# Rotary projections: a shifted-partition rotation in place of a second projection, wider copies, and a new order of the side work

### What is the reference?

```python
h = (emb[x] @ W + b) * sqrt(512)                      # 2 x 1024 x 512
y = layernorm(h)
q, k, v = split(y @ W_qkv.T + b_qkv, heads=16, each=32)
rot = concat(-x[..., 16:], x[..., :16])               # per head, for q and k
q = q * cos + rot(q) * sin
k = k * cos + rot(k) * sin
attn = softmax(causal(q @ k.T / sqrt(32)))
h = h + (attn @ v) @ W_out.T + b_out
h = h + shared_expert(layernorm(h)) + top3_of_7_experts(layernorm(h))
```

### Which lines change?

The second projection and its weights go. The columns of the folded weights of q and k are reordered from (head, dimension) to (dimension, head), so that the 16 rows to be swapped in each head become two blocks of 64 partitions; VectorE multiplies the one projection with the cosines, and each block of 64 partitions with the sines into the other block. ScalarE makes two copies of the high part, and one DMA per head brings all three parts at once, in place of one copy on ScalarE and two DMAs per head. The stacked operands alternate by unit, not by batch; batches are now the outer loop. The first two projections of a unit are made two units ahead and sent a unit ahead. The reciprocal of the sums is taken on a 128 x 16 tile that a DMA gathers; it goes out to DRAM and is spread back. Value copies and the copies of the sums are all on ScalarE; in the opening, two of the low parts are on VectorE.

```diff
 def beside(n):
-            out = spread(n, scores_of(0, 0), 0.02, 0.30) + [(0.36, ("maxima", n, 0))]
-            for p, (start, split) in enumerate(((0.0, 0.1), (0.12, 0.22), (0.35, 0.45), (0.55, 0.65))):
-                out += [(start, ("proj", n + 1, p)), (split, ("split", n + 1, p))]
-                out += [(split + 0.02 * (h + 1), ("top", n + 1, (p, h))) for h in range(HPG)]
-            out += spread(n + 1, scores_of(1, 0), 0.42, 0.66) + spread(n + 1, scores_of(1, 1), 0.66, 0.88)
+            last = n + 2 == UNITS
+            out = spread(n, scores_of(0, 0), 0.02, 0.27) + [(0.33, ("maxima", n, 0))]
+            if n == 0:
+                ends, at = (0.40, 0.64, 0.88), ((0.0, 0.08), (0.06, 0.16), (0.25, 0.35), (0.42, 0.52))
+            else:
+                ends, at = (0.27, 0.58, 0.88), (None, None, (0.16, 0.26), (0.48, 0.58))
+                out += [(0.01, ("send", n + 1, p)) for p in range(2)]
+            if last:
+                ends = (0.25, 0.50, 0.74)
+                out += spread(n + 1, scores_of(0, 0), 0.78, 0.94) + [(0.97, ("maxima", n + 1, 0))]
+                out += [(0.80, ("out_load", n, 0))]
+            for p in range(PROJ):
+                if at[p]:
+                    out += [(at[p][0], ("proj", n + 1, p)), (at[p][1], ("split", n + 1, p)),
+                            (at[p][1], ("send", n + 1, p))]
+            if not last:
+                for p, (start, split) in enumerate(((0.64, 0.74), (0.78, 0.87))):
+                    out += [(start, ("proj", n + 2, p)), (split, ("split", n + 2, p))]
+            out += spread(n + 1, scores_of(1, 0), *ends[0:2]) + spread(n + 1, scores_of(1, 1), *ends[1:3])
+        def normalise(n, Q):
+            out = [[] for _ in range(16)]
+            for at, what in ((0, "gather"), (9, "rec"), (11, "spread"), (15, "scale")):
+                out[at].append(("norm", n, (Q, what)))
 SyncE
-                    sp.wait_ge(hi_ok, place["split", n, p])
-                    send(hi, 1 if j == 0 else 2)
-                    sp.wait_ge(lo_ok, place["split", n, p])
-                    send(lo, 2 if j == 0 else 1)
+                        if n >= 2:
+                            sp.wait_ge(ex, (n - 1) * NH + ST)
+                        lo_done(sp, n, what)
+                        sp.wait_ge(hi_ok, 2 * place["split", n, what])
                         for h in range(HPG):
+                            dst = q3t[0:KS, u, k, h, :] if j == 0 else k3t[0:KS, u, h, k * QB:(k + 1) * QB]
+                            sp.dma_start(dst.bitcast(F32), src[h:P:HPG, :, :]).then_inc(stacked[what][u], 16)
+                        if what == "gather":
+                            sp.dma_start(few[:, :], sums[0:P:DK, o % 2, :].rearrange("h (q c) -> h q c", q=DK)
+                        elif what == "rec":
+                            sp.dma_start(t["recs"][o].rearrange("(p c) -> p c", p=P), few[:, :]).then_inc(rec_out, 16)
+                        elif what == "spread":
+                            src = t["recs"][o].rearrange("(h n) -> h n", n=QB).unsqueeze(1).broadcast_to([HPG, DK, QB])
+                            sp.dma_start(sums[:, o % 2, :], src).then_inc(rec_in[o % 2], 16)
 TensorE, project
-                    for i, w in enumerate((wq, wr)):
-                        free(("proj", n, p), i)
-                        products(pe, ring_bank(("proj", n, p), i)[:, :],
-                                 [(w[:, 0, cols], rs[:, 0, at]), (w[:, 0, cols], rs[:, 1, at]),
-                                  (w[:, 1, cols], rs[:, 0, at])]).then_inc(turned, 1)
+                    free(("proj", n, p))
+                    products(pe, ring_bank(("proj", n, p))[:, :],
+                             [(wq[:, 0, cols], rs[:, 0, at]), (wq[:, 0, cols], rs[:, 1, at]),
+                              (wq[:, 1, cols], rs[:, 0, at])]).then_inc(turned, 1)
 ScalarE
+                        for dst in (high, copy):
+                            act.activation(dst.bitcast(F32R), rows, ACT.Copy).then_inc(hi_ok, 1)
-                    elif kind == "top":
-                        act.activation(dst, rc[h * DK:(h + 1) * DK, p % 2, :], ACT.Copy).then_inc(top_ok, 1)
 VectorE
-                        for i, dst in enumerate((rc, rn)):
-                            dve.tensor_tensor(dst[:, u, :], ring_bank((kind, n, p), i)[:, :],
-                                              cs[:, i, k * QB:(k + 1) * QB], ALU.mult).then_inc(rotated, 1)
+                        dve.tensor_tensor(rows, out[:, :], cs[:, 0, at], ALU.mult).then_inc(rotated, 1)
+                        for a in range(2):
+                            here, there = (slice(i * P // 2, (i + 1) * P // 2) for i in (a, 1 - a))
+                            dve.tensor_tensor(sines[there, :], out[here, :], cs[here, 1, at], ALU.mult
+                                              ).then_inc(rotated, 1)
-                        dve.reciprocal(sums[:, r * w:(r + 1) * w], sums[:, r * w:(r + 1) * w]).then_inc(rec_ok, 1)
+                        dve.reciprocal(few[:, :], few[:, :]).then_inc(rec_ok, 1)
```

More of the change, by code:

```diff
@@ L50, in phase_a @@
 def phase_a(nc, t, keep):
-    ident, rt, rs, wq, wr, w2 = (keep[n] for n in ("ident", "rt", "rs", "wq", "wr", "w2"))
+    ident, rt, rs, wq, w2 = (keep[n] for n in ("ident", "rt", "rs", "wq", "w2"))
     with ExitStack() as ctx:
@@ L215, in _ @@
                 root_of(GT - 1)
[L216 to L224, removed]
+                pool.wait_ge(rstd_ok, GT)
             @block.tensor
@@ L535, in phase_b @@
         e = [pair[:, 0, :, :], pair[:, 1, :, :], keep["e_room"]]
[L536 to L539, removed]
+        pvs = sb("pvs", [P, 2, QB], F32)
+        sums = sb("sums", [P, 2, QB], F32)
+        few = sb("few", [P, HPG * QB // P], F32)
+        rot = [keep["turned"], sb("rot", [P, 3, QB], F32)[:, :, :]]
         set_ = sem("set")
@@ L546, in phase_b @@
         hi_ok = sem("hi_ok")
-        top_ok = sem("top_ok")
         lo_ok = sem("lo_ok")
-        stacked = [[[sem(f"stacked{j}{k}{b}") for b in range(BATCH)] for k in range(2)] for j in range(2)]
+        lo_dve = sem("lo_dve")
+        stacked = [[sem(f"stacked{p}{u}") for u in range(2)] for p in range(2 * NQ)]
         v_ps = sem("v_ps")
         v_act = sem("v_act")
-        v_dve = sem("v_dve")
         smax = sem("smax")
@@ L564, in phase_b @@
         sum_out = sem("sum_out")
+        few_in = sem("few_in")
         rec_ok = sem("rec_ok")
+        rec_out = sem("rec_out")
+        rec_in = [sem(f"rec_in{u}") for u in range(2)]
         norm = sem("norm")
@@ L572, in phase_b @@
         rt, w2 = keep["rt"][0:EMBX, :, :], keep["w2"]
-        wh, wl = ([q3t[:, 0, r, c, :] for c in range(DC)] for r in range(2))
+        wh, wl = ([rs[:, r, c * D:(c + 1) * D] for c in range(DC)] for r in range(2))
         order = [*range(TPB), *range(TPB + SPB, TILES), *range(TPB, TPB + SPB)]
@@ L586, in phase_b @@
         nhalf, gb = small[:, 18:19], small[:, 19:19 + EXPERTS]
-        FIRST_SPLIT = 10
+        FIRST_SPLIT = TILES - 4
+        LO_DVE = 2
         held = sem("held")
@@ L660, in beside @@
         def beside(n):
-            out = spread(n, scores_of(0, 0), 0.02, 0.30) + [(0.36, ("maxima", n, 0))]
             if n + 1 == UNITS:
-                out += [(0.0, ("out_load", n, 0))] + [(0.12 + 0.06 * c, ("out_w", n, c)) for c in range(DC)]
+                out = [(0.01 + 0.02 * c, ("out_w", n, c)) for c in range(DC)]
                 for k, i in enumerate(range(-3, BEATS)):
                     own = beat(i)
-                    out += [(0.40 + 0.085 * (k + j / len(own)), step) for j, step in enumerate(own)]
+                    out += [(0.04 + 0.115 * (k + j / len(own)), step) for j, step in enumerate(own)]
@@ L676, in beside @@
+            out += [(ends[2] + 0.005, ("combine", n + 1, 0)), (ends[2] + 0.04, ("maxima", n + 1, 1))]
             return sorted(out, key=lambda step: step[0])
         def opening():
[L681 to L687, removed]
+            value = iter(range(TILES))
@@ L688, in opening @@
+            out = [("proj", 0, 0), ("proj", 0, 1), ("split", 0, 0), ("send", 0, 0)]
+            out += [("value", 0, next(value)) for _ in range(2)]
+            out += [("proj", 0, 2), ("split", 0, 1), ("send", 0, 1), ("proj", 0, 3)]
+            out += [("value", 0, next(value)) for _ in range(2)]
+            out += [("split", 0, 2), ("send", 0, 2)]
+            out += [("value", 0, next(value)) for _ in range(2)]
+            out += [("split", 0, 3), ("send", 0, 3)]
             out += [("value", 0, next(value)) for _ in range(2)]
@@ L723, in attend @@
                             assert not parts
-                            parts = [("norm", behind[0], (blocks[behind[1]][0], r)) for r in range(RECS)]
+                            parts.extend(normalise(behind[0], blocks[behind[1]][0]))
                     if parts:
-                        out.append(parts.pop(0))
-            assert not ready and not parts
+                        out += parts.pop(0)
+            assert not ready
```

(107 more changed lines are left out.)

117 lines of the change are left out of this document (50 added, 67 removed).

### Where does the old version spend its time?

One profiled execution on the slowest core, in us unless ns is written; L12 is line 12 of the kernel. 1 busy time (PEld: TensorE's weight loads), 2 busy tenths in 40 slices (PEclk: granted clock), 3 DMA queues, 4 the chain that ended last, 5 costly groups with the idle time before them and its releaser, 6 DMA issues.

```text
span 1220.4 us, 19756 instructions
## 1 busy us (share of the span) xinstructions
PE 1155.3 (95%) x6136; PEld 817.1 (67%) x6136; DVE 603.6 (49%) x1322; ACT 533.9 (44%) x969; POOL 380.0 (31%) x376
## 2 busy tenths in 40 slices
PE   5788999999999999998999999999999999999995
PEld 4554544444445445776788888888888888888883
DVE  4586777787777772554763464222332224222221
ACT  4357676676776765342212353222422224222221
POOL 7222333333333311211077113232232233232221
PEclk9899999999999999998999999999999999999998
DMA  5022121121211211422143668333353233333332
GB/s 166 18 70 53 27 62 35 36 52 40 49 45 27 62 45 44 173 105 78 53 143 84 212 220 276 57 57 67 76 138 66 53 57 66 53 61 62 53 61 27
DMA packets 53260, 95.38 MB, mean 78 GB/s; under 512 B 11080, under 2 KB 11336, under 8 KB 53016
## 3 DMA queue, kind: packets, MB, share of 16 engines
q1 hardware_dynamic: 36696, 60.78, 16.1%
q0 software_dynamic: 14144, 28.99, 13.3%
q10 hardware_dynamic: 2304, 4.20, 1.3%
HBM read 49.62 MB, written 27.37 MB: 63 GB/s over the span
## 4 chain that ended last, share of the span: by engine, by line
PE 51%; DVE 1%; DMA 0%; ACT 0%; issue 0%; POOL 0%; ACTq 0%; POOLq 0%; DVEq 0%
PE e_ps_g L46 16%; PE e_ps_u L46 15%; PE e_ps_y L46 15%; PE e_ps_h L1631 3%; PE e_ps_x L1594 2%; DMA out<-shared,e_pairs 0%; POOL out L1555 0%; DVE e_hs L1736 0%; ACT L1290 0%; DVE r_eqt L1317 0%; DVE r_gts L1319 0%; DVE r_eq L1316 0%; DVE r_gt L1315 0%; DVE r_rank L1320 0%; DVE e_xl L1708 0%
## 5 line engine op out<-in xcount | busy, mean ns | idle before, releaser
L1555 POOL DMA_INDIRECT out<-shared,e_pairs x54 | 86.8, 1608 | 336.9 <-ACT shared L1652 308.4
L46 PE MATMUL e_ps_g<-W,e_xh 128*128 (+1 forms) x560 | 180.9, 404 | 2.3 <-DVE e_xl L1708 2.3
L46 PE MATMUL e_ps_y<-W,e_hh 128*128 (+1 forms) x560 | 178.3, 399 | 1.8 <-DVE e_hl L1744 1.8
L46 PE MATMUL e_ps_u<-W,e_xh 128*128 (+1 forms) x560 | 172.5, 389 | 0.0
L1736 DVE TENSOR_TENSOR e_hs<-e_ps_u,e_sg 128x512 f32<-128x512 f32 x70 | 48.4, 691 | 230.9 <-PE e_ps_u L46 230.7
L938 PEld LDWEIGHTS b_sc_t<-W 97*128 97x128 f32 x384 | 69.0, 190 | 138.1 <-ACT b_e L1056 74.2
L938 PE MATMUL b_sc_t<-W 97*128 97x512 f32 (+3 forms) x384 | 146.6, 408 | 7.9 <-ACT b_e L1056 5.8
L1056 ACT ACTIVATE b_e<-b_sc_t 128x512 f32<-128x512 f32 (+3 forms) x256 | 120.1, 485 | 76.4 <-PE b_sc_t L938 73.6
L1121 DVE CUSTOM_DVE_ANT_0 b_ring<-b_ring,mask_q 128x128 f32<-128x128 f32 (+3 forms) x256 | 118.8, 516 | 34.1 <-PE b_ring L918 33.3
L46 PEld LDWEIGHTS e_ps_u<-W,e_xh 128*128 128x128 f32 x560 | 105.1, 188 | 22.0 <-issue 0.3
L918 PE MATMUL b_ring<-W 96*128 96x512 f32 (+3 forms) x384 | 114.2, 354 | 2.0 <-DVE b_mx L1118 0.9
(11 more groups left out here) (210 smaller groups left out, 1826.4 us busy)
## 6 DMA issues: line engine op xcount, KB each, us to landing
shared<-in_w SPq DMA_DIRECT2D x14, 1024.0 KB, 7.0
W<-W SPq DMA_DIRECT2D x128, 64.0 KB, 2.0
W<-b_lo SPq DMA_DIRECT2D x128, 64.0 KB, 2.0
out<-shared SPq DMA_DIRECT2D x32, 256.0 KB, 3.0
shared<-in_wg SPq DMA_DIRECT2D x7, 1024.0 KB, 8.3
xn<-shared SPq DMA_DIRECT2D x16, 256.0 KB, 2.1
shared<-out ACTq DMA_DIRECT2D x16, 256.0 KB, 3.2
shared<-in_qkv_w SPq DMA_DIRECT2D x12, 256.0 KB, 3.7
```

Source lines behind the costliest of these rows:

```text
L46: last = pe.matmul(out, l, r, start=(i == 0), stop=(i == len(terms) - 1))
L1555: pool.indirect_dma_start(out=t["out"], out_offset=bass.IndirectOffsetOnAxis(ap=pairs[:, a.at, 0:1], axis=0), in_=y[:, a.u, :], in_offset= ...
```

### How long did it take before?

| | |
|---|---|
| time, median of 3 runs | 1221.48 us (1220.51 to 1223.94) |
| profiled execution | 1222.47 us, span 1220.4 us |
| TensorE busy | 1155.3 us, 95% of the span |
| VectorE, ScalarE, GpSimd busy | 603.6, 533.9, 380.0 us |
| mean granted TensorE clock | 0.978 of full speed |

### What was expected?

The prediction took TensorE to bound the kernel from 55 to about 560 us; gains of 19, 2, 5 and 2 us, about 28 us in sum, gave 1194 us, range 1180 to 1209.

### Faster or slower?

The edit cost 2.7% of the run time.

The kernel after takes 1254.43 us (median of 4 runs, 1249.48 to 1260.79), the kernel before 1221.89 us: a ratio of 1.0268, with a 95% interval from 1.0209 to 1.0326. It is slower by 32.5 us. The profiled execution took 1258.32 us and spans 1256.6 us; its mean granted clock of TensorE is 0.949. Two of the four executions took 1249.5 and 1250.5 us at a clock of 0.958 and 0.957, and two 1258.3 and 1260.8 us at 0.949, so the profile, one of the longer two, shows some 4 us more of loss than the medians.

A forecast was written before the change was run, and what follows sets the result against it.

The forecast's parts named there:

- The second projections give 19 us of TensorE time: Seven units projected during attention: dropping four second projections per unit, 2.8 us a unit, saves TensorE 19 us.
- I charge nothing in the likeliest case: Sends and the sums' small transfers share one in-order queue, each send waiting for two engines: charged at nothing.
- The full clock was taken for granted: TensorE's matmuls priced from a busy stretch, about 0.69 us per second projection; the sum has no clock term.
- 2 us for smaller waits: Copies leave ScalarE and VectorE loses reciprocals but gains a product; more slack on both was to gain 2 us.
- 5 us in the opening: Before the first scores, a shorter chain from projection to landed copies, and value copies off VectorE, gain 5 us.
- The 2 us at the start of the last unit: TensorE is busy only 7.28 of 10 us there; scores and maxima coming a unit earlier gain 2 us.
- The strongest case against: All eight units lose 4 us to late landings, 32 us, leaving about 1225 us; within 0.3% 0.03, slower 0.04.

### Why was the prediction wrong?

**The main cause.** The work that the change takes from TensorE did go away, but TensorE got more waits, and its granted clock fell after them. Between the first projection and the first expert matmul, work at full speed fell by 21.1 us (475.2 to 454.1), idle time rose by 27.0 us (24.6 to 51.6), and the time lost to the lower clock rose by 30.1 us (14.2 to 44.3): 36 us in sum, between the profiled executions, and 32.5 us between the medians. The largest piece with a single cause was shown by moving one step: with ScalarE's two copies of a projection made two units ahead put a few exponentials later, the kernel took 1239.83 instead of 1254.43 us, a unit took 47.9 instead of 51.2 us, and the time lost to the clock fell from 44.3 to 22.3 us. The reverse was shown on the kernel before: three more copies on ScalarE ahead of one copy in each unit, with nothing else changed, took it from 1223.65 to 1247.26 us. By place, 14.1 of the 36 us lie in the opening with unit 0, 10.8 in the middle units, 9.6 in the last two units and 1.9 at the end; with the one step moved, the middle units took 242.2 us, less than the 246.9 us of the kernel before. The loss of the last two units was not taken apart by a run.

**The second projections give 19 us of TensorE time: right.** The fall of 21.1 us is that term, for all eight units where the forecast counted seven. It is the one size in the sum that was measured as forecast.

**"I charge nothing in the likeliest case" for the waits: the step that failed.** The prediction took TensorE's small waits in the kernel before as given and asked only whether transfers would land late. But the change puts new steps into the in-order list of every engine. At the end of each unit ScalarE did two copies (1.15 us) for the next unit but one ahead of the exponential that TensorE stood waiting for, 1.57 us, and the copies of the products and of the sums came behind it. That ScalarE had less to do in total (487.2 us after, 533.9 before) did not help, since what counts is which copy stands in front of which exponential. The Trainium skill's page "Trainium Architecture — The Big Picture", section "Inside one NeuronCore", says that each engine runs its own stream of instructions and meets the others only through semaphores. The trace agrees: ScalarE waits 0.49 us for GpSimd with TensorE's exponential behind.

**The full clock was taken for granted: failed too.** The price of TensorE's work was read at the full clock, and the sum has no term for a lower one. After the 1.57 us wait the clock was granted at 0.57 and 0.75 in the next two windows of 5 us, its lower level, half of the full clock, for about 7 us, and 3.4 us were lost there; it happened in each of the units 0 to 5.

**2 us for smaller waits: the wrong sign.** The rotation now has three products of 0.69 us on VectorE instead of two, and the projection's PSUM bank stays held until the third is done. TensorE's maxima scores waited 7.4 us for these products (4.5 + 2.9), where in the kernel before they waited 0.3 us. This part was not isolated by a run.

**5 us in the opening: wrong.** The maxima of unit 0 were ready 5.8 us later than before (97.6 and 91.8 us). The chain of one projection did get shorter, but VectorE waited 4.96 us for a landing with the next projection's last step behind it, and the value copies, now all on ScalarE, stood behind the third projection's copies. With the second projection's copies sent before that wait, the first scores came only 1 us earlier (75.07 us, 76.07 before the edit); with the value copies ahead of the third projection as well, they came at 70.65 us and the maxima at 90.56 us. So the gain was there, at about 1 us instead of 5, but not in the order of the change; and most of this 1 us lies ahead of the first projection, which starts at 54.42 us there and at 55.37 before.

**The 2 us at the start of the last unit: not seen as a gain.** From 434.11 us before and 465.45 us after, the last unit's first half took 59.0 us before and 62.0 us after to its copy of the products; part of that is one more tile of the output projection in it. The unit ahead of it, which now holds the last unit's first scores, took 56.7 us where it had taken 50.0. The term was not measured by itself, but no gain shows: the two units took 9.6 us longer.

**The strongest case against, late landings in every unit at 4 us each, 1225 us: not what happened.** In the middle units none of TensorE's waits is put down to a transfer, and the one of 1.57 us went away with two copies on ScalarE moved and the transfers as they were. But transfers did count at both ends. In the opening VectorE waited 4.96 and 4.85 us for landings, and TensorE's 7.80 us stand behind the first of these. At the end the 8 KB gather of the last sums, behind 3 MB of weights, kept VectorE for 6.89 us and TensorE for 3.56 us. With the loads put behind it, VectorE waited 4.26 us for a store instead.

**What stays open.** With five steps of the change put at other places in the lists the kernel took 1231.84 us, still 10 us above the kernel before and 38 us above the forecast. Its profiled execution took 1237.11 us, 14.6 more than that of the kernel before. By its trace the opening with unit 0 takes 6.0 us more than before (87.9 and 81.9), the last two units 8.9 more (117.9 and 109.0), the output projection's end 0.9 more, and the middle units 1.0 less. At the end one tile less is left to do, but TensorE's waits for a normalised tile are 9.6 us where they were 3.0. Whether it is the third product, the output projection's extra tile in the last unit or the order there was not tried.

### What carries over to other kernels?

When work is taken from the engine that sets the time, ask for each step that is moved or added which step of that engine's partner then stands behind it in the same list; the sum of busy times does not tell it. Price a new wait of TensorE at its length and the clock behind it: here 1.57 us of waiting cost 3.4 us more. That is a price and not a certainty: with copies added to the kernel before, three of seven waits of 1.81 us cost no clock. A step that is needed only much later belongs where its engine is idle, not at the first place where its input may be ready.

### What did the runs show of the hardware?

- The clock does not follow the idle time's sum. With one step moved, TensorE's idle time was 50.7 us instead of 51.6, and the time lost to the clock 22.3 us instead of 44.3; and in the kernel before with the extra copies, two stretches with the same 3.19 us busy of 5.00 had a clock of 1.00 and of 0.86, with 0.50 behind the second alone.
- A VectorE product on 64 partitions takes as long as on 128: the two 64x512 products took 0.688 us each, the 128x512 one 0.69 us.
- An 8 KB transfer issued behind three of 1 MB ended VectorE's wait 9.4 us after its issue (539.60 to 548.95 us); in a unit, with nothing ahead of it, 1.8 us (205.06 to 206.90).
